# Row mean and variance on ScalarE (two passes with row sums) in place of VectorE's bn_stats

### What is the reference?

```python
x = x + layernorm(attn(layernorm(x)))     # x: 16 x 256 x 128 f32
x = x + layernorm(moe(layernorm(x)))      # 8 experts, two for each token

def attn(x):   # L = 256, D = 128
    psi, phi = complex projections of x (W_psi, W_phi); gate = sigmoid(x @ W_gate.T + b_gate)
    U = gate * psi
    H = causal convolution of U along the sequence with exp((-exp(log_gamma) + i omega) t |dt|)
    return real(complex(proj(H.real), proj(H.imag)) * conj(phi))    # proj: mean off, over the rms
def layernorm(x, eps=1e-05):
    return (x - mean(x)) / sqrt(var(x) + eps)                       # over the last axis
def moe(x):
    two experts of the highest logits for each token, softmax over the two as weights,
    each expert: (silu(x @ wg.T) * (x @ wu.T)) @ wd.T
```

### What was edited?

ScalarE reads a tile twice: once with Copy, whose accumulator gives each row's sum, and, after the sum has been turned into the negated mean, once with Square and that mean as its bias, whose accumulator gives the sum of squared deviations. The elementwise outputs go to a buffer `junk` that nobody reads. This is done for the input of tiles 4 to 7 (two tiles at the end of ScalarE's slot 0, two at the end of slot 1) and for the residual of tiles 0 to 4 (in ScalarE's slot after `phi_out`, ahead of `sigmoid`). VectorE takes the sums at the start of its slot 2 and in `roots`. VectorE's `residual` moves from behind `scan` to ahead of `drive`. Tiles 5 to 7 keep bn_stats for the residual, tiles 0 to 3 for the input.

```diff
--- before.py
+++ after.py
@@ -208,6 +208,10 @@
         magic, eps_ln, eps_proj, tiny, root_scale = (
             sb(n, [P, NEWTON]) for n in ("magic", "eps_ln", "eps_proj", "tiny", "root_scale"))
         nothing_added, dest_step = (sb(n, [P, J]) for n in ("nothing_added", "dest_step"))
+        BY_ACT = NT - 3
+        junk = sb("junk", [P, TT, D])
+        sum_x, neg_x, sq_x = (sb(n, [P, (NT - 4) * TT]) for n in ("sum_x", "neg_x", "sq_x"))
+        sum_d, neg_d, sq_d = (sb(n, [P, TT]) for n in ("sum_d", "neg_d", "sq_d"))
         rs_a, nm_a = (sb(n, [P, NT * TT]) for n in ("rs_a", "nm_a"))
         rs_c, nm_c, rs_d, nm_d = (sb(n, [P, TT]) for n in ("rs_c", "nm_c", "rs_d", "nm_d"))
         xn = sb("xn", [P, TT, D])
@@ -293,7 +297,7 @@
         names = """x0 x1 xrest vec_in time_in con_in consts_in raw_in down_in pads ends padded
             decay_out setup_w setup_s angle_step v_step p_step split_hi split_lo
             ln1_step h_step root_step ln2_step ln2_stat route_step list_step table_step ln4_step
-            a_rs a_xn a_xT a_x a_gate_mm a_psi_mm a_gate a_u
+            a_sums act_step x_step a_rs a_xn a_xT a_x a_gate_mm a_psi_mm a_gate a_u
             b_phi_mm b_phi b_turn b_v b_g b_back b_h
             c_sq c_inv c_hn c_prod c_o c_rs2 c_on c_x2 c_x2_stat c_rs3 c_rows rows_free c_rT_mm c_rT c_logits_mm c_margin c_onehot c_count
             c_slot c_tanh c_weight first_table table
@@ -475,6 +479,37 @@
                                                 bias=nm_a[:, bass.ds(n * TT + k, 1)], scale=rs_a[:, bass.ds(n * TT + k, 1)])
                 last.then_inc(S.a_xn, 1)
 
+            act_steps = [0]
+
+            def in_turn(ins):
+                act_steps[0] += 1
+                ins.then_inc(S.act_step, 1)
+                act.wait_ge(S.act_step, act_steps[0])
+
+            def sums(at, total, neg, squares, signal):
+
+                for k in range(TT):
+                    last = nc.scalar.activation(junk[:, k, :], at[:, k, :], ACT.Copy, accum_out=total[:, k:k + 1])
+                in_turn(last)
+                in_turn(nc.scalar.activation(neg, total, ACT.Copy, scale=-1.0 / D))
+                for k in range(TT):
+                    last = nc.scalar.activation(junk[:, k, :], at[:, k, :], ACT.Square, bias=neg[:, k:k + 1],
+                                                accum_out=squares[:, k:k + 1])
+                last.then_inc(signal, 1)
+
+            def x_sums(t):
+                cols = slice((t - 4) * TT, (t - 3) * TT)
+                act.wait_ge(S.xrest, 16)
+                wait(act, S.a_sums, t - 4)
+                sums(xt[:, t * TT:(t + 1) * TT, :], sum_x[:, cols], neg_x[:, cols], sq_x[:, cols], S.a_sums)
+
+            def x2_sums(t):
+                act.wait_ge(S.c_x2, t.n + 1)
+                act.wait_ge(S.a_sums, NT - 4)
+                wait(act, S.c_rs3, t.n)
+                wait(act, S.c_x2_stat, t.n)
+                sums(xt[:, t.n * TT:(t.n + 1) * TT, :], sum_d[:], neg_d[:], sq_d[:], S.c_x2_stat)
+
             def x_copy(t):
                 act.wait_ge(S.a_xT, t.n + 1)
                 wait(act, S.b_phi_mm, t.n - 1)
@@ -545,6 +580,8 @@
             def slot(at):
                 if at(1):
                     phi_out(at(1))
+                if at(3):
+                    x2_sums(at(3))
                 if at(0):
                     sigmoid(at(0))
                 if at(2) and not at(0):
@@ -567,6 +604,9 @@
                     square(at(1))
                 if at(3):
                     weights(at(3))
+                if at(0).n < 2:
+                    x_sums(4 + 2 * at(0).n)
+                    x_sums(5 + 2 * at(0).n)
 
             rotation()
             norm(step(0, 2))
@@ -765,6 +805,16 @@
                 root_and(nothing, S.ln1_step, 11, 3, step(part, 2), variance(moments, n), n)
                 scale_shift(moments, n, rs_a[:, first * TT:first * TT + g], nm_a[:, first * TT:first * TT + g], S.a_rs)
 
+            def x_from_sums():
+
+                n = slice(0, (NT - 4) * TT)
+                groups = slice(4 * TT, NT * TT)
+                dve.wait_ge(S.a_sums, NT - 4)
+                root_and(nothing, S.x_step, 9, 1, step(0, 2),
+                         lambda: vec_.scalar_tensor_tensor(var_e[:, n], sq_x[:], 1.0 / D, eps_ln[:, n], ALU.mult, ALU.add), n)
+                vec_.tensor_tensor(rs_a[:, groups], y_[:, n], root_scale[:, n], ALU.mult)
+                vec_.scalar_tensor_tensor(nm_a[:, groups], neg_x[:], ROOT_SCALE, y_[:, n], ALU.mult, ALU.mult).then_inc(S.a_rs, 1)
+
             def gated(t):
 
                 dve.wait_ge(S.a_gate, t.n + 1)
@@ -830,7 +880,10 @@
                         last = vec_.scalar_tensor_tensor(var_e[:, nh], sq_sum[:], 1.0 / D, tiny[:, nh], ALU.mult, ALU.add)
                     if tr:
                         dve.wait_ge(S.c_x2_stat, tr.n + 1)
-                        last = variance(moments_d, nr)()
+                        if tr.n < BY_ACT:
+                            last = vec_.scalar_tensor_tensor(var_e[:, nr], sq_d[:], 1.0 / D, eps_ln[:, nr], ALU.mult, ALU.add)
+                        else:
+                            last = variance(moments_d, nr)()
                     return last
                 root_and(other, S.root_step, 9, 1, t, fill, slice(0 if th else 2 * TT, 3 * TT if tr else 2 * TT))
                 if th:
@@ -842,7 +895,11 @@
                     vec_.reciprocal(h_inv[:], half[:, nh]).then_inc(S.c_inv, 1)
                 if tr:
                     wait(dve, S.c_rows, tr.n)
-                    scale_shift(moments_d, nr, rs_d[:], nm_d[:], S.c_rs3)
+                    if tr.n < BY_ACT:
+                        vec_.tensor_tensor(rs_d[:], y_[:, nr], root_scale[:, nr], ALU.mult)
+                        vec_.scalar_tensor_tensor(nm_d[:], neg_d[:], ROOT_SCALE, y_[:, nr], ALU.mult, ALU.mult).then_inc(S.c_rs3, 1)
+                    else:
+                        scale_shift(moments_d, nr, rs_d[:], nm_d[:], S.c_rs3)
 
             def times_phi(t):
                 dve.wait_ge(S.c_hn, t.n + 1)
@@ -863,7 +920,7 @@
 
             def x2_stats(t):
                 dve.wait_ge(S.c_x2, t.n + 1)
-                link = chained(S.ln2_stat, 1, t)
+                link = chained(S.ln2_stat, 1, step(t.n - BY_ACT, 2))
                 statistics(link, lambda k: xt[:, bass.ds(t.n * TT + k, 1), :].rearrange("p a d -> p (a d)"), moments_d, TT, S.c_x2_stat)
 
             def route(t, gap):
@@ -989,14 +1046,13 @@
             x_stats(1, 2, 2)
 
             def slot(at):
-                if at(0) and isinstance(at(0).n, int) and at(0).n == 2:
-                    x_stats(2, 4, NT - 4)
+                if at(0).n == 2:
+                    x_from_sums()
+                if at(3):
+                    residual(at(3))
                 if at(1):
                     drive(at(1))
                     scan(at(1))
-                if at(3):
-                    residual(at(3))
-                    x2_stats(at(3))
                 if at(2):
                     roots(at(2), at(2), at(3), (lambda gap: list_rows(at(4), gap)) if at(4) else nothing)
                 if at(1):
```

### Where does the old version spend its time?

The page is one execution under the profiler, slowest core; times in us unless marked ns, Lnnn a source line. Parts: engine busy times, 40 slices in busy tenths (PEclk is TensorE's granted clock), DMA queues, the critical chain, the costliest instruction groups (busy, mean ns, idle before and its releaser), DMA issues. The chain is left out here.

```text
span 443.9 us, 8286 instructions
## 1 busy us (share of the span) xinstructions
PE 337.3 (76%) x1977; PEld 276.0 (62%) x1978; DVE 284.5 (64%) x1055; ACT 245.3 (55%) x666; POOL 177.2 (40%) x245
## 2 busy tenths in 40 slices
PE   0676467765849475998899459999999999995580
PEld 0353445463818274977798358888888888884230
DVE  6899999999999999777756013333333333331286
ACT  3724356657575656478755125666566566563054
POOL 0000000284757665767677723433344444444000
PEclk9998588889697888999999689999999999998596
DMA  7311202030303122123221221111111111110935
GB/s 223 121 31 40 72 1 71 6 103 19 113 14 107 33 90 61 38 82 76 56 67 60 74 61 39 54 43 46 49 48 48 48 48 42 48 32 30 312 110 145
DMA packets 30096, 30.62 MB, mean 69 GB/s; under 512 B 4352, under 2 KB 24832, under 8 KB 30064
## 3 DMA queue, kind: packets, MB, share of 16 engines
q1 hardware_dynamic: 25744, 21.33, 17.4%
q0 software_dynamic: 4320, 8.92, 6.0%
HBM read 18.23 MB, written 12.01 MB: 68 GB/s over the span
## 5 line engine op out<-in xcount | busy, mean ns | idle before, releaser
L400 POOL DMA_INDIRECT lists<-rows,slot_u x64 | 82.4, 1288 | 19.2 <-issue 18.6
L1336 PE MATMUL ps<-w_down,h_T 128*128 x568 | 76.1, 277 | 0.9 <-ACT gate L597 0.9
L1145 DVE TENSOR_TENSOR rot<-ps,u 128x512 f32<-128x512 f32 x71 | 49.0, 690 | 43.0 <-PE ps L1319 39.5
L431 POOL DMA_INDIRECT results<-gate,x_in x71 | 69.9, 984 | 13.8 <-POOL carrier L430 11.2
L1139 DVE TENSOR_TENSOR pb_rows<-ps,pb_hi 128x128 fp32r<-128x128 f32 x71 | 20.5, 289 | 80.3 <-ACT pb_hi L582 80.2
L1336 PEld LDWEIGHTS ps<-w_down,h_T 128*128 128x128 f32 x568 | 69.9, 194 | 1.3 <-issue 1.3
L1319 PE MATMUL ps<-w_hi,pb_hi 128*128 x142 | 63.9, 450 | 4.1 <-DVE rot L1145 4.1
L592 ACT ACTIVATE h_T<-ps 128x512 f32<-128x512 f32 x71 | 42.5, 599 | 36.1 <-PE ps L1326 36.0
L1319 PE MATMUL ps<-w_hi,pb_rows 128*128 x142 | 57.6, 406 | 0.0
L1319 PE MATMUL ps<-w_lo,pb_hi 128*128 x142 | 57.5, 405 | 0.0
L587 ACT ACTIVATE u<-ps 128x512 f32<-128x512 f32 x71 | 42.5, 599 | 21.0 <-PE ps L1319 20.5
(11 more groups left out here) (172 smaller groups left out, 657.1 us busy)
## 6 DMA issues: line engine op xcount, KB each, us to landing
x_in<-lists SPq DMA_DIRECT2D x71, 65.0 KB, 1.8
raw<-experts SPq DMA_DIRECT2D x8, 512.0 KB, 4.0
w_hi<-results SPq DMA_DIRECT2D x8, 512.0 KB, 7.4
w_down<-experts SPq DMA_DIRECT2D x8, 256.0 KB, 4.3
out<-xt SPq DMA_DIRECT2D x8, 256.0 KB, 2.5
results<-gate,x_in POOLq DMA_INDIRECT x71, 2.3
lists<-rows,slot_u POOLq DMA_INDIRECT x64, 2.5
lists<-raw SPq DMA_DIRECT2D x8, 65.0 KB, 1.7
```

The lines of the kernel that those rows point to most:

```text
L400: nc.gpsimd.indirect_dma_start(lists, bass.IndirectOffsetOnAxis(ap=slot_u[:, t.mod, j:j + 1], axis=0), rows[:, t.mod, j // TOPK, j % TOPK, ...
L431: nc.gpsimd.indirect_dma_start(results, bass.IndirectOffsetOnAxis(ap=x_in[:, t.mod, DEST:DEST + 1].bitcast(U32), axis=0), y_out[:, t.mod % ...
L1145: vec_.tensor_tensor(hidden[:, t.mod % 2, :], ps_gu(t, 1), silu[:, t.mod % 2, :], ALU.mult).then_inc(S.m_h, 1)
L1336: last = pe.matmul(ps_y, h_T[:, t.mod % 2, c * P:(c + 1) * P], w_down_cols[:, bass.ds(col + c * D, D)], start=(c == 0), stop=(c == IC - 1))
```

### How long did it take before?

| | |
|---|---|
| time, median of 3 | 447.24 us (447.18 to 448.1) |
| profiled execution | 445.69 us, span 443.9 us |
| busy: PE, DVE, ACT, POOL | 337.3, 284.5, 245.3, 177.2 us |

### What happened to the run time?

New time over old: 1.044, so slower.

| | before | after |
|---|---|---|
| median | 447.21 us | 467.31 us |
| single times | 446.61 to 448.1 | 466.57 to 467.49 |
| ratio | | 1.044, 95% interval 1.0416 to 1.0465 |
| profiled span | 443.9 us | 464.4 us |
| VectorE busy, ScalarE busy | 284.5, 245.3 us | 275.0, 272.1 us |

What follows compares the result with a forecast made beforehand. VectorE was taken to set the pace, now waiting for ScalarE's sums: 14.5 us in the residual slots plus 6.1 for the input sums made 20.6 us more, some slack perhaps returning one, so 467 us, range 459 to 475.

Steps and rivals of the forecast that it cites:

- what VectorE sheds: On VectorE: 1.3 us for each of five residual tiles, 4.4 us for inputs of tiles 4 to 7, 10.7 us.
- the price of the sums: On ScalarE: 3.3 us a tile, with copies at some 0.28, squares 0.40, about 0.6 for the negated mean.
- the residual slots: Slots 3 to 7: VectorE stands until the sums end, 2.9 us later in each slot, 14.5 us in all.
- the input sums: Inputs of tiles 4 to 7: sums end at 44.7, the root at 46.9, so drive begins 6.1 us later.
- ScalarE's idle time would hide the sums: ScalarE does the sums inside its waits, VectorE never stands, 10.7 us come off: 436.5 us; chance of faster 0.05.
- VectorE's own new order: Slots 3 to 7: residual moved ahead makes VectorE stand 1.72 us each for o_n, 8.6 us; no chance given.

### Why was the prediction right on the time, and which steps of it missed?

**Main cause.** VectorE, which set the pace, now stands until ScalarE has done the row sums, and ScalarE can start them only where they stand in its own fixed order. In each of the five slots with a residual sum it has the scaled o_n, eight squares, tanh and phi to do first; the sums then take 3.2 us, and the roots (VectorE's short steps for the inverse square roots, which need the variance) start 2.4 us later than before. In all VectorE waited 28.9 us that it had not waited before, for 10.0 us less work in the slots. With the first pass of the residual's sums left out the kernel took 458.57 us, the wait at the roots fell from 9.5 to 2.9 us and five slots ran 6.5 us shorter; that ties the time to the length of ScalarE's chain. This agrees with the Trainium skill, PSUM — Partial Sum Buffer, Engine vs sequencer instructions: ScalarE's and VectorE's queues are strictly first in, first out.

**Right: what VectorE sheds is not what counts.** The prediction saw 10.7 us of work go from VectorE and did not subtract them as a gain, since each stretch ends with the later of two engines. VectorE was busy for 10.0 us less in the slots (9.5 in the whole kernel), and the time rose by 20.1.

**Right: the price of the sums.** It put one tile's sums at 3.3 us, with copies at 0.28 and squares at 0.40. They took 3.2 us (115.25 to 118.48): copies 0.29 apart, squares 0.385 apart, and 0.5 for settling and the negated mean. The Trainium skill, ScalarE: Activation LUTs, What ACT_TABLE_LOAD costs, gives an ACTIVATE with immediates 186 ns and one with a pointer bias 280 ns, each with 0.833 ns an element more; worked out for 128 elements that is an estimate of 293 and 387 ns. The trace agrees for the squares, 0.39 to 0.40 us throughout, and for the copies of the first input sums, 0.29 to 0.31 us; the copies of the residual's sums took 0.34 to 0.36 us each, though they too started 0.29 apart.

**Missed in size: the residual slots.** The prediction had the roots 2.9 us later in each of five slots, 14.5 us. It was 2.4 us each, 12.0 us. It let the sums begin 0.1 us behind the end of phi, where they began 0.96 us behind its start, overlapping its end (1.11 us long); it took 3.3 us for sums of 3.2; and it counted from VectorE's first root instruction, 0.1 us ahead of the one that needs the residual's variance. Its own times (sums to 108.1, roots from 105.29) also give 2.8 us and not 2.9. With the residual's sums moved alone (461.28 us in all) the slots from the turn-back of tile 1 to that of tile 6 took 114.76 us against 102.74, again 12.0.

**Right in mechanism, near in size by luck: the input sums.** Predicted were 6.1 us: sums that end at 44.7, a root that ends at 46.9, against a drive (VectorE's step ahead of the scan) at 40.77. Measured: sums to 44.63, drive at 46.81. But the slots of this execution began 0.54 us earlier, and from that start it is 6.6 us. The prediction had u (the first use of the projections) about 1 us late in slot 1 and the next wait taking that up. It was 1.6 us late by the clock of the trace and 2.1 from the turn of tile 0, since the six projection matmuls took 4.51 us at a granted clock of 0.62 and not 2.81 at 1.00. It was also taken up only in part: ScalarE then stood 0.77 us for TensorE ahead of its squares, and its second sums began 17.4 us behind the turn of tile 0, where phi, which had stood in their place, had come 16.7 us behind it.

**Missed: TensorE's clock behind the slots.** The sum had nothing for it. The drain took 28.50 us between its turn-backs and not 27.13, with gate and up matmuls at 0.63 us and not 0.39 and a granted clock of 0.65 and not 0.82, and another 2.0 us came between the 22nd and the 26th expert tile. By the end the shift was 20.5 us, 2.5 more than the 18.0 at the end of the slots. That stood against the 2.5 us by which the residual slots had been put too high, so the total of 20.6 us came near the measured 20.1 because two errors cancelled. In the two kernels whose drain had 0.81 and 0.82, one with the residual's sums ahead of phi and one without their first pass, the drain was shorter than in the changed kernel by 0.7 and 1.3 us. With the input's root one slot later it had 0.76 and was shorter by 1.3 too, so the mean clock of the drain alone does not give its length. No experiment set the clock by itself; how much of the total it is stays an estimate from these rows.

**The range.** The 459 to 475 us were put down to sums of 2.8 to 4.0 us a tile. In the prediction's own terms seven such sums count, five in the residual slots and two in slot 1, and that gives some 463 to 472 us: the range was wider than its working. The measured 467.31 us lies in both.

**The rivals.** That ScalarE's idle time would hide the sums (436.5 us) fails on where the idle time lies. From 15 to 182 us of the kernel before most of it was ahead of o_n, which the residual needs, and ahead of w_hi, for a load:

```profile
ACT o_n L518 <- DVE nm_c L756: 19.9, 6, 4.1
ACT w_hi L543 <- DMA raw<-experts: 19.1, 7, 6.2
```

In the slot from 99.7 to 108 us, VectorE was done with the residual at 104.03 and began the roots at 105.29, and ScalarE, busy with phi up to 104.66, was idle for 0.6 us between the two: the sums need 3.2. That VectorE's own new order was the cause fails too: with the residual put back behind drive the kernel took 467.12 us, and 6 us only moved from the wait for o_n (8.6 to 2.6) to that for the sums (9.5 to 16.0).

### What carries over to other kernels?

Work moved from the busiest engine to an idler one comes off the path only if the idle time lies between the work's input and its first reader; lay the other engine's queue beside it and count from the common event (here nm_c, the result of VectorE that o_n waits for) to the first reader on both sides. When a wait is taken away, look at what else the same queue now delays: putting the input's root a slot later removed an 8.8 us wait and brought u forward by 5.5 only, and with the sums ahead of phi one wait fell by 4.9 us, others grew, and five slots were 2.4 us shorter. When a change stretches one stage, TensorE's clock in the next can differ too (0.65 and not 0.82 in the drain here).

### What did the runs show of the hardware beyond that?

- An accumulator output on ScalarE costs a second instruction: `ACTIVATION_READ_ACCUMULATOR`, 0.19 us (up to 0.25 right behind phi or the squares), of which about half overlaps with the next ACTIVATE, so that Copies of 128 x 128 f32 with row sums start 0.29 us apart. Two passes over four groups take 3.2 us on ScalarE, where bn_stats and bn_aggr took 1.26 us on VectorE.
- The granted clock in the same drain was 0.65, 0.66, 0.76, 0.81 or 0.82 with small shifts of the stages ahead of it, and single times of the variants lay up to 6 us apart (462.55 to 468.36 for one kernel) where those of the changed kernel lay within 1 us.
